# Pruned attention: reciprocals on the diagonal of the transposing product, a norm's finish on GpSimd, more tile copies on VectorE

## The chip, the cores and the metric

The kernel runs on one core of a Trainium2 chip. The metric is the device time of one execution in microseconds (us). Engines: PE is TensorE (PEld its weight loads), DVE is VectorE, ACT is ScalarE, POOL is GpSimd, SP issues transfers. A difference under about 0.5% (10 us) can't be told from none here.

## The reference

Two decoder layers on x [8, 512, 256], with experts and recurrent and masked attention in them. The change lies in one part, the pruned cross attention of the first layer (16 heads of 16 columns, 128 heads over the 8 batches), and in the layer norm and the routing behind it:

```
def _pruned_attention(q, k, v):
    scores = einsum('bhqd,bhkd->bhqk', q, k) / sqrt(16)
    scores = softmax(scores, axis=-1)
    keep = int(512 * 0.9)                      # 460 of 512 columns
    col_sum = sum(scores, axis=2)
    _, idx = top_k(col_sum, keep)
    mask = zeros.at[idx].set(1.0)
    return einsum('bhqk,bhkd->bhqd', scores * mask, v)

x = layernorm(x + pruned_attention(...) @ Wo.T + bo)
probs = softmax(x @ Wr); w_topk, e_topk = top_k(probs, 2)   # then 8 experts of 1024 places
```

All of it is in float32 but the product q k, which is bf16.

## The kernel before, in words

Four stages follow each other. The one that the change touches, attention with routing, runs from about 303 to 1110 us of the profiled execution. Its loop takes the 128 heads in turn, from about 305 to 975 us: head n = 16 b + 8 u + h is head h of group u of batch b. Every engine has its program written out by hand in that loop, and counting semaphores tie the engines together. So the order of the work on an engine is fixed, and an instruction that waits holds all behind it.

One head goes through this chain, over three turns of the loop:

1. PE: `scores` (L1337), bf16, into the PSUM buffers `ps_s[0]` and `ps_s[1]`, two tiles each.
2. DVE: `maxima` (L1066), one per buffer; ACT: exp (L971), four of 128 x 512 into `probs` in SBUF, each with the row's sum.
3. DVE: `reciprocal` of the sums (L1060), one turn later, in the turn of the next head.
4. POOL: `normalize` (L905), four of 128 x 512, in place in `probs`.
5. PE: `turn` (L1350), another turn later, 16 transposes of 128 x 128, four to a tile of `ps_t`.
6. `copy_tile`, four of 128 x 512 for a head, PSUM to `probT` in SBUF, each with the column sums: DVE (L736) takes tile t of the turn h of a group where (h, t) is in `BY_VECTOR`, ACT (L738) takes the rest.
7. A turn of the group later: the column sums go through PE, DVE searches the smallest 52 by rounds of eight (L1087, L1095), masks the values, and PE multiplies (L1323).

Behind this loop's heads hangs the work of earlier batches, put at fixed (u, h): POOL adds the bias `bo` to x (`add_bias`, L914) in (1, 5); DVE adds the attention's output (`add`, L1112) at the end of the turns (1, 6) and (1, 7), `stats` in (0, 0); POOL takes the root (`root`, L892) in (0, 1) ahead of that head's `normalize`; DVE finishes the norm (`finish`, L1134: four of 128 x 256, minus mean, times the root) in (0, 2) ahead of nothing but the next head's maxima; `places` (L1192 to L1213) are worked out at the end of (0, 1) from the fourth batch on.

The turn of the loop on DVE begins with these calls:

```
for n in range(LAST):
    b, u, h, g = place_of(n)
    maxima(n, 0)
    reciprocal(n - 1)
    copy_tile(dve, n, 0)
    ...
    maxima(n, 1)
    copy_tile(dve, n, 1)
    copy_tile(dve, n, 2)
    search(g - 1, h, (1, 2, 3) if h == HU - 1 else (1, 2))
    copy_tile(dve, n, 3)
```

Of the kernel before, what the change touches and what calls it, by code (L numbers as in the profile page):

```python
# [10 lines left out]
ALU = mybir.AluOpType  # L11
# [625 lines left out]
def stage_attend_route(nc, a, route_w, route_i, route_s, early, late, k):  # L637
# [9 lines left out]
    BY_VECTOR = ((0, 1), (1, 1), (2, 0), (3, 0), (5, 1))  # L647
    LAST = N + 2
    with ExitStack() as ctx:
        r = Room(nc, ctx, "xa")  # L650
        probT = [room[:, :].rearrange("p (j t s) -> p j t s", t=T, s=S) for room in (early, late)]
        probs = [r.sb(f"probs{u}", [P, T, S]) for u in range(NP)]
        q = [r.sb(f"q{u}", [NK, CH, S], BF16) for u in range(2)]
# [9 lines left out]
        left = r.sb("left", [HU, S])  # L663
        warm = r.sb("warm", [P, 1])
        m8 = r.sb("m8", [HU, 8])
        kept = r.sb("kept", [HU, S])
# [5 lines left out]
        xsT = r.sb("xsT", [P, DH, 2, P])  # L672
# [188 lines left out]
        def _(pool):  # L861
# [38 lines left out]

            def normalize(n):
                pool.wait_ge(rinv_up, n + 1)
                apart(pool, past_pool)
                for t in range(T):
                    ins = pool.tensor_scalar(probs[n % NP][:, t, :], probs[n % NP][:, t, :], rinv[n % 2][:, t:t + 1], 1.0,  # L905
                                             ALU.mult, ALU.mult)
                ins.then_inc(norm_up, 1)
# [8 lines left out]
            for n in range(LAST):  # L916
# [10 lines left out]
                if b >= 2 and (u, h) == (0, 1):  # L927
                    mean_square(b - 2)
# [15 lines left out]
            root(B - 1)  # L944
            mean_square(B - 1)
# [15 lines left out]
        def _(act):  # L961
# [13 lines left out]
            def turned_rows(b, i, dst, src):  # L975
                act.wait_ge(xt_up, 2 * b + i + 1)
                if dst is xsT:
                    wait(act, xT_st, 32 * b + 16 * i)
                    act.wait_ge(fn_st, 16)
                else:  # L980
# [7 lines left out]
            def turned_output(g):  # L988
                act.wait_ge(vals_up, g + 1)
                wait(act, y_up, 2 * (g // 2))  # L990
                act.activation(oT[:, g % 2, :], ps_v[:, :], ACT.Copy).then_inc(oT_up, 1)
# [51 lines left out]
        def _(dve):  # L1043
# [87 lines left out]
            def finish(b):  # L1131
                dve.wait_ge(scale_up, b + 1)
                for t in range(T):
                    ins = dve.tensor_scalar(x_in[b % 2][:, t, :], x_in[b % 2][:, t, :], mv[:, t, 0:1], scale[:, t:t + 1],  # L1134
                                            ALU.subtract, ALU.mult)
                ins.then_inc(fin_up, 1)

# [102 lines left out]
            for n in range(LAST):  # L1240
# [19 lines left out]
                if b >= 2 and (u, h) == (0, 2):  # L1260
                    finish(b - 2)
# [14 lines left out]
            finish(B - 2)  # L1276
# [22 lines left out]
            finish(B - 1)  # L1299
# [15 lines left out]
        def _(pe):  # L1315
# [25 lines left out]
            def turn(m, t):  # L1341
# [7 lines left out]
                for i in range(T):  # L1349
                    ins = pe.transpose(ps_t[t % 2][:, i * P:(i + 1) * P], probs[m % NP][:, i, t * P:(t + 1) * P], ident[:, :])  # L1350
                ins.then_inc(t_up, 1)

            def masks(g):
# [9 lines left out]
                for t in range(T):  # L1363
                    ins = pe.transpose(ps_m[:, t * HU:(t + 1) * HU], kept[:, t * P:(t + 1) * P], ident[0:HU, 0:HU])
# [1189 lines left out]
```

## Time and profile before

| what | value |
|---|---|
| median of 3 runs | 2052.47 us (2051.48 to 2060.23) |
| profiled execution: its time | 2057.51 us |
| profiled execution: span of the trace | 2055.5 us |
| busy over the whole span | PE 1844.1, DVE 1249.7, ACT 976.9, POOL 615.1 us |

The shares of the whole span mix stages with different limits; the loop over the heads is about a third of it, and what matters in it is read below stretch by stretch. From the fourth batch on, a batch takes 85.2 to 85.4 us and looks like the one before it, so one such period (718.98 to 804.35 us here) is looked at closely. In a timeline an arrow in brackets names what ended the idle time ahead of a row.

### The profile page before, as it was taken

The page shows a single profiled execution, that of the slowest core. Times are in us where ns is not written, and L with a number is a line of the kernel's source. Part 1 is how long each engine was busy: PE and PEld are TensorE (multiplying, and loading weights), DVE is VectorE, ACT ScalarE, POOL GpSimd, SP SyncE. Part 2 cuts the span into 40 slices and gives each one's busy share as a digit, 9 for nine tenths or more (in the row PEclk, how much of TensorE's full clock was granted, in tenths as well). Part 3 has the DMA queues.
Part 4 walks back from the last instruction along what each step waited for, and adds up shares of the span by engine and source line. Part 5 has one row for each costly group of instructions (what it writes and reads, how often), then busy time and mean ns, then how long its engine had stood idle before and what let it go on. Part 6 is the DMA issues. An engine that isn't in the chain of part 4 may idle for free. (4 is left out here: it accounts for less than half of the span.)

```text
span 2055.5 us, 26201 instructions
## 1 busy us (share of the span) xinstructions
PE 1844.1 (90%) x8441; PEld 1084.2 (53%) x8441; DVE 1249.7 (61%) x2929; ACT 976.9 (48%) x2532; POOL 615.1 (30%) x795
## 2 busy tenths in 40 slices
PE   7897667889898888988879999999789999999997
PEld 5554344455445444445445556565455566556553
DVE  2584336888899899998611211221567667765655
ACT  4334349998898998989222111111232223222210
POOL 2000006555566666766430001000433213301100
PEclk9998878999999999999989999999899999999999
DMA  5245642122131222311762343431411201100000
GB/s 205 93 150 184 200 154 66 46 63 73 37 104 60 80 78 56 100 60 49 235 198 81 122 134 123 148 108 62 154 57 37 66 21 47 47 11 16 11 11 21
DMA packets 163800, 183.24 MB, mean 89 GB/s; under 512 B 19380, under 2 KB 143531, under 8 KB 162640
## 3 DMA queue, kind: packets, MB, share of 16 engines
q1 hardware_dynamic: 157520, 165.39, 25.4%
q0 software_dynamic: 6144, 16.18, 2.5%
q8 instruction: 68, 1.11, 0.2%
q14 instruction: 68, 0.56, 0.1%
HBM read 118.95 MB, written 63.18 MB: 89 GB/s over the span
## 5 line engine op out<-in xcount | busy, mean ns | idle before, releaser
L905 POOL TENSOR_SCALAR xa_probs<-xa_probs,xa_small 128x512 f32<-128x512 f32 x512 | 344.8, 690 | 245.2 <-DVE xa_small L1060 245.2
L971 ACT ACTIVATE xa_probs<-xa_ps_s,xa_small 128x512 f32<-128x512 f32 x512 | 358.8, 734 | 40.2 <-DVE xa_small L1066 36.3
L1066 DVE TENSOR_REDUCE xa_small<-xa_ps_s 128x2 f32<-128x1024 f32 x256 | 309.1, 1208 | 43.7 <-PE xa_ps_s L1337 43.6
L1350 PE MATMUL xa_ps_t<-xa_ident,xa_probs 128*128 128x128 f32 x2048 | 309.9, 285 | 17.1 <-DVE early L736 7.1
L1350 PEld LDWEIGHTS xa_ps_t<-xa_ident,xa_probs 128*128 128x128 f32 x2048 | 231.2, 143 | 152.8 <-ACT early L738 43.8
L2404 PE MATMUL ta_ps_e<-late,ta_x5T 128*128 128x512 f32 x512 | 244.7, 614 | 1.8 <-DVE ta_acc L2154 1.7
L1337 PE MATMUL xa_ps_s<-xa_k,xa_q 96*128 96x512 bf16 x496 | 153.1, 391 | 53.2 <-ACT xa_probs L971 51.4
L2154 DVE SCALAR_TENSOR_TENSOR ta_acc<-ta_ps_e,ta_gate,ta_acc 128x256 f32<-128x256 f32 x256 | 123.5, 482 | 102.9 <-PE ta_ps_e L2404 96.5
L1600 ACT ACTIVATE ex_hid<-ex_ps_g 128x512 f32<-128x512 f32 x64 | 38.2, 597 | 275.9 <-PE ex_ps_u L1697 273.0
L1651 DVE TENSOR_TENSOR ex_hid<-ex_hid,ex_ps_u 128x512 f32<-128x512 f32 x64 | 44.0, 687 | 186.0 <-ACT ex_hid L1600 183.3
L2404 PEld LDWEIGHTS ta_ps_e<-late,ta_x5T 128*128 128x128 f32 x512 | 99.0, 198 | 103.9 <-issue 88.5
L738 ACT ACTIVATE early<-xa_ps_t 128x512 f32<-128x512 f32 x216 | 133.8, 641 | 9.7 <-PE xa_ps_t L1350 9.3
L738 ACT ACTIVATE late<-xa_ps_t 128x512 f32<-128x512 f32 x216 | 133.5, 650 | 10.2 <-PE xa_ps_t L1350 10.2
L971 ACT ACTIVATION_READ_ACCUMULATOR xa_probs<-xa_ps_s,xa_small 128x1 f32 x512 | 129.6, 253 | 0.0
L1697 PE MATMUL ex_ps_g<-ex_xsT,early 128*128 128x512 f32 x256 | 121.1, 595 | 2.1 <-ACT ex_xsT L1582 2.1
L1697 PE MATMUL ex_ps_u<-ex_xsT,early 128*128 128x512 f32 x256 | 121.3, 597 | 0.0
L1707 PE MATMUL ex_ps_d<-early,ex_hid 128*128 128x256 f32 x512 | 113.4, 379 | 0.1
L1707 PEld LDWEIGHTS ex_ps_d<-early,ex_hid 128*128 128x128 f32 x512 | 96.0, 190 | 13.3 <-DVE ex_hid L1651 0.5
L1337 PEld LDWEIGHTS xa_ps_s<-xa_k,xa_q 96*128 96x128 bf16 x496 | 34.2, 99 | 124.8 <-ACT xa_probs L971 82.7
L1844 POOL DMA_INDIRECT ta_rows<-scratch_results,route_i x56 | 55.0, 981 | 90.7 <-POOLq L34 74.8
L1697 PEld LDWEIGHTS ex_ps_u<-ex_xsT,early 128*128 128x128 f32 x256 | 49.2, 192 | 62.3 <-issue 62.3
L1662 DVE COPY ex_out<-ex_ps_d 128x1024 f32<-128x1024 f32 x16 | 19.6, 1224 | 98.4 <-PE ex_ps_d L1707 98.4
(355 smaller groups left out, 3043.0 us busy)
## 6 DMA issues: line engine op xcount, KB each, us to landing
scratch_qk_parts<-front_w_all SPq DMA_DIRECT2D x16, 768.0 KB, 5.6
xa_q<-scratch_qk_parts SPq DMA_DIRECT2D x186, 64.0 KB
xa_k<-scratch_qk_parts SPq DMA_DIRECT2D x186, 64.0 KB
scratch_buf<-late SPq DMA_DIRECT2D x8, 1024.0 KB, 5.0
early<-in_L_ffn_Wg SPq DMA_DIRECT2D x16, 512.0 KB
early<-in_L_ffn_Wu SPq DMA_DIRECT2D x16, 512.0 KB
early<-in_L_ffn_Wd SPq DMA_DIRECT2D x16, 512.0 KB
ex_xs<-scratch_buf SPq DMA_DIRECT2D x16, 512.0 KB, 5.2
```

The costliest lines, as they stand in the source:

```text
L738: eng.activation(dst, src, ACT.Copy, accum_out=out).then_inc(copied[t], 1)
L905: ins = pool.tensor_scalar(probs[n % NP][:, t, :], probs[n % NP][:, t, :], rinv[n % 2][:, t:t + 1], 1.0, ALU.mult, ALU.mult)
L971: ins = act.activation(probs[n % NP][:, t, :], ps_s[j][:, t % 2, :], ACT.Exp, bias=nmax[n % 2][:, t:t + 1], accum_out=rsum[n % 2][:, t:t + 1])
L1066: dve.tensor_reduce(nmax[n % 2][:, 2 * j:2 * j + 2], ps_s[j][:, :, :], AX.X, ALU.max, negate=True).then_inc(max_up, 1)
L1337: ins = pe.matmul(ps_s[j][:, t % 2, :], q_[:, n % CH, t * P:(t + 1) * P], keys[:, n % CH, :], start=True, stop=True)
L1350: ins = pe.transpose(ps_t[t % 2][:, i * P:(i + 1) * P], probs[m % NP][:, i, t * P:(t + 1) * P], ident[:, :])
L1651: dve.tensor_tensor(hid[m % 2][:, j, :], hid[m % 2][:, j, :], ps_u[j % 2][:, :], ALU.mult).then_inc(hid_up, 1)
L1697: ins = pe.matmul(ps[:, :], wt[:, h, j * P:(j + 1) * P], xsT[u][:, h, :], start=(h == 0), stop=(h == DH - 1))
L1707: ins = pe.matmul(ps_d[:, t, :], hid[u][:, j, t * P:(t + 1) * P], wd[u][:, j, :], start=(j == 0), stop=(j == FT - 1))
L1844: pool.indirect_dma_start(out=rows[b % 2][:, n, t, :], out_offset=None, in_=a["results"], in_offset=bass.IndirectOffsetOnAxis(ap=route_i[: ...
L2154: dve.scalar_tensor_tensor(acc[c % 2][:, t, :], ps_e[n % 2][:, i, :], gate[c % 2][:, t, e:e + 1], acc[c % 2][:, t, :], ALU.mult, ALU.add). ...
L2404: ins = pe.matmul(ps_e[n % 2][:, :, :].rearrange("p e d -> p (e d)"), x5T[c % 2][:, h, t * P:(t + 1) * P], ew[:, h, e:e + 2, :].rearrange( ...
```

## The change

- **Normalising.** `normalize` no longer writes `probs`. It builds `diag[n % 2]`, four 128 x 128 tiles with the reciprocals on the diagonal (the identity times the reciprocal of each row), and waits for the turned tiles of the head before last, which read the same buffer. `turn` multiplies the exponentials by that tile in an ordinary f32 product where it transposed the normalised ones against the identity; the count of 16 to a head stays.
- **Finish.** The four instructions of `finish` move from DVE, turn (0, 2), to POOL, turn (0, 1), between that head's `normalize` and `mean_square`; for the last two batches likewise.
- **Copies.** (6, 1) joins `BY_VECTOR`, so that one of the four copies of each group's seventh turn goes from ACT to DVE, 16 in all.
- **Room.** `kept` shares a tile with `left`, and `xsT` (the turned rows for the routing) lies on the second half of `oT` (the attention's output, turned). For that ACT's `turned_rows` and every second `turned_output` wait for each other's readers.


```diff
@@ -644,12 +644,13 @@
-    BY_VECTOR = ((0, 1), (1, 1), (2, 0), (3, 0), (5, 1))
+    BY_VECTOR = ((0, 1), (1, 1), (2, 0), (3, 0), (5, 1), (6, 1))
...
+        diag = [r.sb(f"diag{u}", [P, T, P]) for u in range(2)]
...
@@ -660,16 +661,16 @@
-        left = r.sb("left", [HU, S])
+        marks = r.sb("marks", [P, S])
+        left, kept = marks[0:HU, :], marks[32:32 + HU, :]
...
-        kept = r.sb("kept", [HU, S])
...
-        xsT = r.sb("xsT", [P, DH, 2, P])
+        xsT = oT[:, 1, :].rearrange("p (h t q) -> p h t q", h=DH, q=P)
@@ -898,12 +899,18 @@
+            def finish(b):
+                pool.wait_ge(scale_up, b + 1)
+                for t in range(T):
+                    ins = pool.tensor_scalar(x_in[b % 2][:, t, :], x_in[b % 2][:, t, :], mv[:, t, 0:1], scale[:, t:t + 1],
+                                            ALU.subtract, ALU.mult)
+                ins.then_inc(fin_up, 1)
+
             def normalize(n):
                 pool.wait_ge(rinv_up, n + 1)
-                apart(pool, past_pool)
-                for t in range(T):
-                    ins = pool.tensor_scalar(probs[n % NP][:, t, :], probs[n % NP][:, t, :], rinv[n % 2][:, t:t + 1], 1.0,
-                                             ALU.mult, ALU.mult)
+                wait(pool, t_up, 4 * (n - 1))
+                for t in range(T):
+                    ins = pool.tensor_scalar(diag[n % 2][:, t, :], ident[:, :], rinv[n % 2][:, t:t + 1], 1.0, ALU.mult, ALU.mult)
                 ins.then_inc(norm_up, 1)
@@ -925,6 +932,7 @@
                 if b >= 2 and (u, h) == (0, 1):
+                    finish(b - 2)
                     mean_square(b - 2)
                 if b >= 1 and (u, h) == (1, 5):
                     add_bias(b - 1)
@@ -942,6 +950,7 @@
             root(B - 1)
+            finish(B - 1)
             mean_square(B - 1)
@@ -977,6 +986,7 @@
                 if dst is xsT:
                     wait(act, xT_st, 32 * b + 16 * i)
                     act.wait_ge(fn_st, 16)
+                    act.wait_ge(y_up, 2 * b + 2)
                 else:
                     act.wait_ge(vals_up, 2 * B - 1)
                 act.activation(dst[:, :, :, :], src[:, :, :, :], ACT.Copy).then_inc(xsT_up, 1)
@@ -988,6 +998,11 @@
             def turned_output(g):
                 act.wait_ge(vals_up, g + 1)
                 wait(act, y_up, 2 * (g // 2))
+                if g % 2:
+                    act.wait_ge(fn_st, 16)
+                    held = g - 1
+                    wait(act, xT_st, 16 * held)
+                    wait(act, lg_up, held)
                 act.activation(oT[:, g % 2, :], ps_v[:, :], ACT.Copy).then_inc(oT_up, 1)
@@ -1128,13 +1143,6 @@
-            def finish(b):
-                dve.wait_ge(scale_up, b + 1)
-                for t in range(T):
-                    ins = dve.tensor_scalar(x_in[b % 2][:, t, :], x_in[b % 2][:, t, :], mv[:, t, 0:1], scale[:, t:t + 1],
-                                            ALU.subtract, ALU.mult)
-                ins.then_inc(fin_up, 1)
@@ -1257,8 +1265,6 @@
...
-                if b >= 2 and (u, h) == (0, 2):
-                    finish(b - 2)
...
@@ -1273,7 +1279,6 @@
-            finish(B - 2)
...
@@ -1296,7 +1301,6 @@
-            finish(B - 1)
@@ -1347,7 +1351,8 @@
                 for i in range(T):
-                    ins = pe.transpose(ps_t[t % 2][:, i * P:(i + 1) * P], probs[m % NP][:, i, t * P:(t + 1) * P], ident[:, :])
+                    ins = pe.matmul(ps_t[t % 2][:, i * P:(i + 1) * P], probs[m % NP][:, i, t * P:(t + 1) * P], diag[m % 2][:, i, :],
+                                    start=True, stop=True)
                 ins.then_inc(t_up, 1)
@@ -1361,7 +1366,7 @@
-                    ins = pe.transpose(ps_m[:, t * HU:(t + 1) * HU], kept[:, t * P:(t + 1) * P], ident[0:HU, 0:HU])
+                    ins = pe.transpose(ps_m[:, t * HU:(t + 1) * HU], kept[:, t * P:(t + 1) * P], ident[32:32 + HU, 32:32 + HU])
```

On POOL, around the turn (0, 1) of a batch, where `root` and `mean_square` of the batch two before stand, the rows before are these (the names are what is written, then what is read):

```order
L905 TENSOR_SCALAR xa_probs<-xa_probs,xa_small 128x512 x16
L914 TENSOR_TENSOR xa_x_in<-xa_x_in,xa_bo 128x1024
L905 TENSOR_SCALAR xa_probs<-xa_probs,xa_small 128x512 x12
L892 TENSOR_TENSOR xa_small<-xa_small 128x4
L905 TENSOR_SCALAR xa_probs<-xa_probs,xa_small 128x512 x4
L895 TENSOR_TENSOR xa_small<-xa_small 128x4
L897 TENSOR_TENSOR xa_small<-xa_small 128x4
L899 TENSOR_TENSOR xa_small<-xa_small 128x4
```

With the change the same place reads:

```order
L913 TENSOR_SCALAR xa_diag<-xa_ident,xa_small 128x128 x16
L921 TENSOR_TENSOR xa_x_in<-xa_x_in,xa_bo 128x1024
L913 TENSOR_SCALAR xa_diag<-xa_ident,xa_small 128x128 x12
L893 TENSOR_TENSOR xa_small<-xa_small 128x4
L913 TENSOR_SCALAR xa_diag<-xa_ident,xa_small 128x128 x4
L905 TENSOR_SCALAR xa_x_in<-xa_x_in,xa_mv,xa_small 128x256 x4
L896 TENSOR_TENSOR xa_small<-xa_small 128x4
L898 TENSOR_TENSOR xa_small<-xa_small 128x4
L900 TENSOR_TENSOR xa_small<-xa_small 128x4
```

The head's normalising is four of 128 x 128 in place of four of 128 x 512, and the four rows of the finish (L905 of the changed kernel) stand behind that head's and ahead of `mean_square` and the next head's.

On DVE, in the turns (0, 1) and (0, 2) behind `places`, these rows stood around the finish:

```order
L1066 TENSOR_REDUCE xa_small<-xa_ps_s 128x2
L1060 RECIPROCAL xa_small<-xa_small 128x4
L736 TENSOR_SCALAR early,xa_colsum<-xa_ps_t 128x512
L1066 TENSOR_REDUCE xa_small<-xa_ps_s 128x2
L1134 TENSOR_SCALAR xa_x_in<-xa_x_in,xa_mv,xa_small 128x256 x4
L1066 TENSOR_REDUCE xa_small<-xa_ps_s 128x2
```

With the change the two maxima follow each other without it:

```order
L1081 TENSOR_REDUCE xa_small<-xa_ps_s 128x2
L1075 RECIPROCAL xa_small<-xa_small 128x4
L737 TENSOR_SCALAR early,xa_colsum<-xa_ps_t 128x512
L1081 TENSOR_REDUCE xa_small<-xa_ps_s 128x2 x2
L1075 RECIPROCAL xa_small<-xa_small 128x4
```

The four rows of L1134 between two maxima are gone from there; nothing takes their place.

On DVE, in the turn (1, 6), around the `add` of the first half (L1112, here writing `xa_x_in` 128 x 512), these rows stood before:

```order
L1066 TENSOR_REDUCE xa_small<-xa_ps_s 128x2
L1060 RECIPROCAL xa_small<-xa_small 128x4
L1087 MAX xa_m<-xa_left 8x8
L1066 TENSOR_REDUCE xa_small<-xa_ps_s 128x2
L1095 MATCH_REPLACE xa_left<-xa_m,xa_left 8x512
L1087 MAX xa_m<-xa_left 8x8
L1112 TENSOR_TENSOR xa_x_in<-xa_ps_m,xa_x_in 128x512
```

With the change:

```order
L1081 TENSOR_REDUCE xa_small<-xa_ps_s 128x2
L1075 RECIPROCAL xa_small<-xa_small 128x4
L1102 MAX xa_m<-xa_marks 8x8
L1081 TENSOR_REDUCE xa_small<-xa_ps_s 128x2
L737 TENSOR_SCALAR late,xa_colsum<-xa_ps_t 128x512
L1110 MATCH_REPLACE xa_marks<-xa_m,xa_marks 8x512
L1102 MAX xa_m<-xa_marks 8x8
L1127 TENSOR_TENSOR xa_x_in<-xa_ps_m,xa_x_in 128x512
```

A copy of a turned tile (L737 of the changed kernel) has come in ahead of the search's rows and of the `add`.

## Rows read from the trace of the kernel before

**Rows 1.** Busy us of each engine (x instructions), TensorE clock, DMA share, GB/s, by stretch.
```profile
341.10:378.90 37.80, 29.02 (x171) 16.50 (x171) 32.83 (x58) 37.80 (x123) 21.55 (x32) 1.00 0.17 52
462.10:548.50 86.40, 79.00 (x509) 44.57 (x509) 73.77 (x161) 78.09 (x244) 47.78 (x69) 0.94 0.20 62
718.98:735.45 16.47, 14.27 (x105) 7.55 (x106) 15.81 (x43) 12.95 (x41) 9.83 (x14) 1.00 0.06 17
735.45:764.57 29.12, 25.01 (x167) 14.55 (x165) 27.46 (x54) 28.34 (x90) 21.40 (x31) 1.00 0.35 112
764.57:773.43 8.86, 8.82 (x64) 3.97 (x65) 7.09 (x27) 8.09 (x26) 6.08 (x9) 1.00 0.21 69
773.43:798.10 24.67, 23.17 (x156) 13.25 (x155) 21.66 (x53) 23.96 (x75) 16.23 (x22) 1.00 0.24 60
...
719.00:804.35 85.35, 75.63 (x509) 42.08 (x509) 78.02 (x186) 77.65 (x243) 56.24 (x77) 1.00 0.25 75
```

**Rows 2.** Timeline from 718 us, period five: start, length, engine, line, operands, [idle before].
```profile
719.91 1.04 PE L1350 MATMUL xa_ps_t<-xa_ident,xa_probs 128*128 128x128 f32 x8
...
730.66 0.60 PE L1350 MATMUL xa_ps_t<-xa_ident,xa_probs 128*128 128x128 f32 x4
...
731.83 0.69 ACT L971 ACTIVATE xa_probs<-xa_ps_s,xa_small 128x512 f32<-128x512 f32 x1 [1.74 <-DVE xa_small L1066]
...
733.46 2.08 DVE L1134 TENSOR_SCALAR xa_x_in<-xa_x_in,xa_mv,xa_small 128x256 f32<-128x256 f32 x4
...
734.04 0.60 PE L1337 MATMUL xa_ps_s<-xa_k,xa_q 96*128 96x512 bf16 x2
...
735.45 1.21 DVE L1066 TENSOR_REDUCE xa_small<-xa_ps_s 128x2 f32<-128x1024 f32 x1
...
736.76 0.69 ACT L971 ACTIVATE xa_probs<-xa_ps_s,xa_small 128x512 f32<-128x512 f32 x1 [0.41 <-DVE xa_small L1066]
```

**Rows 3.** Timeline from 792 us, the same period, its second half.
```profile
792.98 2.69 POOL L905 TENSOR_SCALAR xa_probs<-xa_probs,xa_small 128x512 f32<-128x512 f32 x4 [2.69 <-DVE xa_small L1060]
...
795.64 2.35 POOL L914 TENSOR_TENSOR xa_x_in<-xa_x_in,xa_bo 128x1024 f32<-128x1024 f32 x1
...
798.10 0.69 DVE L1112 TENSOR_TENSOR xa_x_in<-xa_ps_m,xa_x_in 128x512 f32<-128x512 f32 x1 [2.14 <-POOL xa_x_in L914]
```

**Rows 4.** Groups of VectorE by form, 300 to 980 us: count, busy us, mean ns, idle.
```profile
L736 DVE TENSOR_SCALAR_CACHE_REDUCE late<-xa_ps_t 128x512 f32<-128x512 f32 x40 | 26.9, 674 | 6.1 <-PE xa_ps_t L1350 6.1
...
L1112 DVE TENSOR_TENSOR xa_x_in<-xa_ps_m,xa_x_in 128x512 f32<-128x512 f32 x14 | 9.6, 683 | 15.0 <-POOL xa_x_in L914 15.0
...
L1192 DVE TENSOR_SCALAR xa_half<-xa_pos 128x32 f32<-128x32 f32 x5 | 3.1, 628 | 0.0
...
L1195 DVE TENSOR_TENSOR xa_pos<-xa_pos,xa_far 128x32 f32<-128x32 f32 x5 | 2.8, 563 | 0.2
...
L1197 DVE TENSOR_TENSOR xa_pos<-xa_pos,xa_half 128x32 f32<-128x32 f32 x5 | 1.0, 192 | 0.2
```

**Rows 5.** Groups of GpSimd by form, the whole execution.
```profile
L926 POOL TENSOR_SCALAR xa_xsT<-xa_xsT,xa_pf 128x128 f32<-128x128 f32 x4 | 1.4, 372 | 0.0
```

**Rows 6.** Timeline from 753 us: two copies of ScalarE behind each other.
```profile
753.93 0.62 ACT L738 ACTIVATE early<-xa_ps_t 128x512 f32<-128x512 f32 x1
...
754.50 0.63 ACT L738 ACTIVATE early<-xa_ps_t 128x512 f32<-128x512 f32 x1
```

**Rows 7.** Timeline of TensorE at 33 us: ordinary f32 products of 128 columns.
```profile
32.90 1.95 PE L542 MATMUL front_ps_h<-late 128*128 128x128 f32 x16
34.69 1.95 PE L542 MATMUL front_ps_g<-late 128*128 128x128 f32 x16
```

**Rows 8.** Weight loads of TensorE, the costliest groups of the page: count, busy us, mean ns.
```profile
L1350 PEld LDWEIGHTS xa_ps_t<-xa_ident,xa_probs 128*128 128x128 f32 x2048 | 231.2, 143 | 152.8 <-ACT early L738 43.8
...
L1697 PEld LDWEIGHTS ex_ps_u<-ex_xsT,early 128*128 128x128 f32 x256 | 49.2, 192 | 62.3 <-issue 62.3
```

**Rows 9.** Timeline of the last batch, behind the loop over heads.
```profile
1025.34 1.37 DVE L1134 TENSOR_SCALAR xa_x_in<-xa_x_in,xa_mv,xa_small 128x256 f32<-128x256 f32 x4
```

## The prediction

> **What bounds the kernel now.** I took the stretches first, since shares of the whole span say nothing of one stage. Over one batch of 85.35 us PE is busy for 75.63, DVE 78.02, ACT 77.65 and POOL 56.24 us, with the granted clock at 1.00, which is the higher level [rows 1]. Three engines lie within 10% of the period, so none bounds all of it. Cut where the bound changes, the batch shows this [rows 1]: in the first three heads DVE has 15.81 of 16.47 us; in the next 29.12 us ACT has 28.34; then PE has 8.82 of 8.86; in the second group's last heads (24.67 us) ACT has 23.96, PE 23.17, DVE 21.66. So the reader should look for what an edit frees on the engine that bounds its own stretch, and for how soon the next engine stops it.
>
> The timelines then name two stalls that recur in each batch. At the end of DVE's stretch, DVE does the finish for 2.08 us from 733.46, while the scores that the next maxima read are over at 734.64 (734.04 + 0.60); the maxima start at 735.45, and ACT, which wants them, had been idle for 0.41 us at 736.76 and for 1.74 at 731.83 [rows 2]. In turn (1, 6) DVE's add waits 2.14 us for POOL: the head's normalising (2.69 us from 792.98) stands ahead of the bias (2.35 us from 795.64) on POOL, and the next maxima stand behind the add on DVE [rows 3]. DVE's groups give 15.0 us of that wait in all, seven times 2.14 [rows 4].
>
> **The change, part by part.** The sum is made against the profiled execution's own 2057.51 us, 5.04 us over the median of the runs; at the end it is taken off the median.
>
> *Normalising on POOL.* Four of 128 x 128 instead of 128 x 512. The trace has four such instructions elsewhere on POOL, 1.4 us for four [rows 5]; against 2.69 that is 1.29 us less for each head. Most of it buys nothing, since POOL has 56 of 85 us to do. It counts where POOL is waited for, at the add: 1.29 off 2.14. The copy that comes in ahead of that add (0.67 us on DVE [rows 4]) lies in what is left of the wait, 0.85 us, and costs nothing; if the wait were gone altogether it would cost its 0.67. The next limit is ACT in that stretch: 23.96 less one copy of 0.57 (the pitch of two behind each other [rows 6]) leaves 23.39 of 24.67, room for 1.28. PE has 1.50 of room. I take 1.27, seven times: **-8.9**. Ends: 0, if POOL's price is by instruction and not by width, and 2.14 x 7 = 15.0, if the whole wait went. The diagonals' new wait, for the turned tiles of the head before last, is met: the last of them stand on PE in the turn of the loop before the one in which DVE takes the reciprocals that POOL waits for anyway. If it were late, the bias, the scatters and `mean_square` behind it on POOL would be late too, and DVE's add with them.
>
> *First heads of a batch.* Two things leave DVE. In `places`, beside POOL's normalising, two small instructions take 628 and 563 ns, while one of the same size a little later takes 192 [rows 4]: 0.44 + 0.37 = 0.81 us that a shorter normalising should free, in the five batches that have them. I choose all of it: that normalising starts in step with the maxima ahead of places, and 1.4 us of it would be over before places begin; `root`, which then comes forward on POOL, is what POOL does now where the 192 is measured. And the finish leaves: 0.81 us of it can be had before the scores stop DVE (735.45 - 734.64), 0.41 before ACT has no idle time left [rows 2]. I take 0.50, nearer to ACT's end because ACT bounds what follows. (0.81 + 0.50) x 5, and 0.5 for the one earlier batch without places: **-7.1**. Ends: 0.41 x 6 = 2.5 and (1.74 + 0.41) x 6 = 12.9, all of ACT's idle time there. On POOL the finish takes four of 128 x 256, between 1.4 us (128 x 128) and 2.69 (128 x 512), say 2.0; it replaces 1.29 saved on that head, so the next normalising has its 5 us as before. The turned rows that wait for the finish come in turn (0, 4), and the scatters a group later.
>
> *Copies from ACT to DVE.* Sixteen, 0.57 us of ACT each. They pay where ACT bounds: in the 29.12-us stretch of the batches from the third on (six), where DVE's 27.46 + 0.67 = 28.13 stays below 29.12 - 0.57 = 28.55, and in the first three groups, before the routing begins, where ACT has 37.80 of 37.80 us and DVE 32.83 [rows 1]. 9 x 0.57 = **-5.1**. The second group's copies are in the first term. Ends: 0, if DVE with its 98% takes it back, and 16 x 0.57 = 9.1.
>
> *The products.* 2048 transposes become ordinary f32 products. Eight transposes take 1.04 us, four 0.60: 110 ns for one more [rows 2]. Ordinary f32 products of 128 columns start 1.79 us apart by sixteens: 112 ns each [rows 7]. So 2 ns each, and where a group follows a wait, a weight load of 192 in place of 143 ns shows [rows 8], 0.05 us. In the PE-bound 8.86 us some 27 products in seven groups stand: 0.05 + 0.35 = 0.4 us, six times: **+2.4**. Ends: 0, and 128 times 4 x 0.05 + 16 x 0.002 = 30 us if PE were the bound all along, which it is for a tenth of the batch.
>
> The Trainium skill speaks against this edit: by its page "FP8 and Floating Point Precision", section "TensorE Precision Notes", true FP32 takes four passes through the array. By that rule a product would cost several times a transpose, and the sum would be that of rival E below; by the row it is 112 to 110 ns, and I go by the row.
>
> *Last batch.* The finish behind the loop (1.37 us from 1025.34 [rows 9]) goes to POOL at 2.0, as above: **+0.6**, ends 0 and 1.3. The shared room for `xsT` makes ACT wait for output products and stores that lie turns back: 0, and at the dear end one head's time (5.3 us, the period over 16) in each batch, were such a store late.
>
> Sum: -8.9 - 7.1 - 5.1 + 2.4 + 0.6 = -18.1 us: 2039.4 against the profiled execution, and 2052.47 - 18.1 = 2034.4 against the median, given as **2034.0 us**.
>
> **The rivals.**
>
> *B, ACT takes half back (-5 to -13, about 2043).* ACT has 77.65 of 85.35 us [rows 1] and PE 75.63; when DVE's stalls go, each next head may meet ACT or PE at once. For it: ACT's 97% in two stretches. Against: the change takes 1.14 us from ACT in each batch.
>
> *C, POOL's price is by instruction (about 2047).* Then 128 x 128 costs nearly as much as 128 x 512, the add still waits and places stay blocked: only the copies and 2.5 of the finish come, less 2.4: -5. Against it the four rows at 372 ns [rows 5].
>
> *D, more comes (-25 to -33, about 2024).* The batch that ran at 0.94 of the clock took 86.40 us although it has no places and DVE only 73.77 busy [rows 1]; 0.06 of it is some 5 us. If products keep TensorE at its higher level where transposes did not, 5 to 10 us come on top, and the whole of the stalls. The Trainium skill's page "TensorE: Matmul & The Clock Gate", section "Part 4: PE-mode transpose", has it that the clock's full rate doesn't engage for transposes. The trace mostly disagrees: the batches with as many transposes ran at 1.00 [rows 1].
>
> *E, slower: the product takes passes.* At four times its columns' time a product would cost some 213 ns against 110, 16 x 104 = 1.66 us more for a head, where PE has (85.35 - 75.63) / 16 = 0.61 idle: 1.05 x 128 = +134, about 2187. It decides from 38 ns more for a product on. Against it the 112 ns [rows 7], of the same type, shape and engine.
>
> **How the numbers follow.** My forecast (-13 to -23 us, 2029 to 2040) has 0.55, B 0.20, C 0.08, D 0.10, E 0.04, no effect at all 0.03. The range of 2024 to 2047 leaves out E, half of D and a little of B and C, under 0.2. A change of 0.5% is 10.3 us (2042.2), about what can be told from none. Faster by more: 0.55 + 0.10 + half of B = 0.75; slower by more: E and a mishap, 0.05; same: 0.20.
>
> **What would show it.** Right: normalising of four in 1.3 to 1.5 us; the add's wait from 15.0 to about 6 us; the two rows of places near 0.2 us; maxima at once behind the scores in (0, 3); products 110 to 115 ns apart; periods near 82.6 us (85.35 - 1.27 - 1.31 - 0.57 + 0.4) and first groups shorter by about 0.6. Wrong: products over 120 ns apart, or DVE's new copies waiting for turned tiles; POOL's four over 2 us; ACT's idle time unchanged though DVE's stalls are gone.

## The result and the profile after

The changed kernel takes 2143.66 us (median of 4, 2140.89 to 2144.25) where the kernel before, run beside it, takes 2052.89: a ratio of 1.0438 (1.0417 to 1.0460), 91 us slower. The forecast was 2034, with 0.05 for slower. The profiled execution took 2144.1 us, with a span of 2142.2.

The time went into the loop over the heads. In one profiled execution of each kernel, from the first head's reciprocals to the last one's, it is 746.5 us instead of 665.1, 81.4 more; from there to the first product of the experts 105.0 instead of 99.7, 5.3 more; all that follows is within 2 us of before.

On the changed kernel's page, among the costliest groups (count, busy us and mean ns of one, then the idle time before), stand the turning products and the diagonals:

```profile
L1354 PEld LDWEIGHTS xa_ps_t<-xa_diag,xa_probs 128*128 128x128 f32 x4096 | 498.1, 192 | 66.0 <-issue 24.9
L1354 PE MATMUL xa_ps_t<-xa_diag,xa_probs 128*128 128x128 f32 x4096 | 508.7, 277 | 0.0
...
L913 POOL TENSOR_SCALAR xa_diag<-xa_ident,xa_small 128x128 f32<-128x128 f32 x512 | 180.6, 369 | 460.8 <-DVE xa_small L1075 424.9
```

The reader is to see the count. The program still calls 2048 products, 16 to a head; the trace has 4096 records, two for each f32 product, where a transpose was one of 2048 [rows 8]. The next view is the busy time of each engine in 600 us of the loop (columns as in [rows 1]: busy us with instructions in brackets, then the granted clock), and in one batch:

```profile
345.00:945.00 600.00, 599.52 (x4729) 468.66 (x4729) 475.44 (x1051) 496.19 (x1495) 224.53 (x484) 1.00 0.20 61
```

```profile
775.00:871.70 96.70, 96.69 (x766) 75.61 (x765) 77.95 (x185) 78.95 (x237) 40.48 (x81) 1.00 0.21 67
```

PE, once busy for 75.63 of 85.35 us [rows 1], is busy for 96.69 of 96.7; DVE, ACT and POOL all have idle time now, and the clock stands at its higher level. The timeline of PE shows how it is filled (start, length, engine, line, operands):

```profile
791.71 0.61 PE L1341 MATMUL xa_ps_s<-xa_k,xa_q 96*128 96x512 bf16 x2
792.15 1.95 PE L1354 MATMUL xa_ps_t<-xa_diag,xa_probs 128*128 128x128 f32 x16
793.93 0.60 PE L1341 MATMUL xa_ps_s<-xa_k,xa_q 96*128 96x512 bf16 x2
794.37 1.95 PE L1354 MATMUL xa_ps_t<-xa_diag,xa_probs 128*128 128x128 f32 x16
...
797.24 0.66 PE L1404 MATMUL xa_ps_m<-xa_ident,xa_x_in 128*128 128x128 f32 x4
```

Four products are eight records; sixteen records, eight products, take 1.95 us, the very number that ordinary products took elsewhere in the kernel before [rows 7]. Nothing waits between them. The chain that was to get shorter now waits for PE, as the grouped waits from 462 to 975 us say (total us, times, longest):

```profile
ACT late L739 <- PE xa_ps_t L1354: 52.2, 111, 1.4
DVE xa_small L1081 <- PE xa_ps_s L1341: 52.2, 84, 2.3
ACT early L739 <- PE xa_ps_t L1354: 40.9, 70, 1.4
```

What the change did on the other engines can be seen as well. On DVE (grouped by form, 300 to 980 us: count, busy us, mean ns, idle before) the add of the attention's output no longer waits for POOL, and the two small rows of `places` are short:

```profile
L1127 DVE TENSOR_TENSOR xa_x_in<-xa_ps_m,xa_x_in 128x512 f32<-128x512 f32 x12 | 8.3, 692 | 2.5 <-PE xa_ps_m L1392 2.5
...
L1203 DVE TENSOR_TENSOR xa_pos<-xa_pos,xa_far 128x32 f32<-128x32 f32 x5 | 1.0, 192 | 0.2
...
L1200 DVE TENSOR_SCALAR xa_half<-xa_pos 128x32 f32<-128x32 f32 x5 | 0.9, 176 | 0.0
```

They answer to 15.0 us of waiting, 563 and 628 ns before [rows 4]. On POOL, in turn (0, 1) of a batch, the four diagonals take 1.42 us as forecast; the four of the finish take 4.82:

```profile
781.05 1.42 POOL L913 TENSOR_SCALAR xa_diag<-xa_ident,xa_small 128x128 f32<-128x128 f32 x4 [3.39 <-DVE xa_small L1075]
782.46 4.82 POOL L905 TENSOR_SCALAR xa_x_in<-xa_x_in,xa_mv,xa_small 128x256 f32<-128x256 f32 x4
787.26 1.03 POOL L896 TENSOR_TENSOR xa_small<-xa_small 128x4 f32<-128x4 f32 x1
...
788.71 1.41 POOL L913 TENSOR_SCALAR xa_diag<-xa_ident,xa_small 128x128 f32<-128x128 f32 x4
```

And behind the loop, in the last batch, PE waits for that finish, while DVE's last row ahead of the finish's end is over at 1109.59:

```profile
1108.22 4.85 POOL L905 TENSOR_SCALAR xa_x_in<-xa_x_in,xa_mv,xa_small 128x256 f32<-128x256 f32 x4
...
1113.12 1.11 PE L1404 MATMUL xa_ps_m<-xa_ident,xa_x_in 128*128 128x128 f32 x4 [5.75 <-POOL xa_x_in L905]
```

### The profile page after: what moved, and what is told of

It reads as the page before. It is cut to its first block and busy times, and to the rows that moved or that the text cites. A ratio compares the mean times of both kernels' runs of the same rounds, so it can differ in the third digit from the quotient of the medians.

```text
span 2142.2 us, 30315 instructions
## 1 busy us (share of the span) xinstructions
PE 2002.8 (93%) x10489; PEld 1347.4 (63%) x10489; DVE 1253.0 (58%) x2929; ACT 985.9 (46%) x2500; POOL 489.2 (23%) x827
## 3 DMA queue, kind: packets, MB, share of 16 engines
q8 instruction: 84, 1.38, 0.3%
## 5 line engine op out<-in xcount | busy, mean ns | idle before, releaser
L1354 PEld LDWEIGHTS xa_ps_t<-xa_diag,xa_probs 128*128 128x128 f32 x4096 | 498.1, 192 | 66.0 <-issue 24.9
L1354 PE MATMUL xa_ps_t<-xa_diag,xa_probs 128*128 128x128 f32 x4096 | 508.7, 277 | 0.0
L980 ACT ACTIVATE xa_probs<-xa_ps_s,xa_small 128x512 f32<-128x512 f32 x512 | 348.5, 696 | 2.9 <-DVE xa_small L1081 2.9
L913 POOL TENSOR_SCALAR xa_diag<-xa_ident,xa_small 128x128 f32<-128x128 f32 x512 | 180.6, 369 | 460.8 <-DVE xa_small L1075 424.9
L739 ACT ACTIVATE late<-xa_ps_t 128x512 f32<-128x512 f32 x208 | 124.2, 601 | 73.4 <-PE xa_ps_t L1354 72.2
L739 ACT ACTIVATE early<-xa_ps_t 128x512 f32<-128x512 f32 x208 | 125.7, 612 | 59.8 <-PE xa_ps_t L1354 59.0
L1341 PE MATMUL xa_ps_s<-xa_k,xa_q 96*128 96x512 bf16 x496 | 148.8, 381 | 0.5 <-ACT xa_probs L980 0.4
L980 ACT ACTIVATION_READ_ACCUMULATOR xa_probs<-xa_ps_s,xa_small 128x1 f32 x512 | 111.4, 217 | 0.0
L1702 PEld LDWEIGHTS ex_ps_g<-ex_xsT,early 128*128 128x128 f32 x256 | 48.6, 190 | 56.6 <-issue 55.8
L1102 DVE MAX8 xa_m<-xa_marks 8x8 f32<-8x512 f32 x112 | 75.1, 670 | 5.1
```

The lines of the kernel that those rows point to most:

```text
L739: eng.activation(dst, src, ACT.Copy, accum_out=out).then_inc(copied[t], 1)
L913: ins = pool.tensor_scalar(diag[n % 2][:, t, :], ident[:, :], rinv[n % 2][:, t:t + 1], 1.0, ALU.mult, ALU.mult)
L980: ins = act.activation(probs[n % NP][:, t, :], ps_s[j][:, t % 2, :], ACT.Exp, bias=nmax[n % 2][:, t:t + 1], accum_out=rsum[n % 2][:, t:t + 1])
L1102: dve.max(m8[:, :], left[:, :]).then_inc(pick, 1)
L1341: ins = pe.matmul(ps_s[j][:, t % 2, :], q_[:, n % CH, t * P:(t + 1) * P], keys[:, n % CH, :], start=True, stop=True)
L1354: ins = pe.matmul(ps_t[t % 2][:, i * P:(i + 1) * P], probs[m % NP][:, i, t * P:(t + 1) * P], diag[m % 2][:, i, :], start=True, stop=True)
```

## The experiments

Each ran beside the kernel before on the same chip; ratios are to it, with the 95% interval.

**The products left, the two moves undone.** The finish is DVE's again and (6, 1) is out; the diagonals, the products and the shared room stay.

```diff
-    BY_VECTOR = ((0, 1), (1, 1), (2, 0), (3, 0), (5, 1), (6, 1))
+    BY_VECTOR = ((0, 1), (1, 1), (2, 0), (3, 0), (5, 1))
...
-                    finish(b - 2)
                     mean_square(b - 2)
...
+                if b >= 2 and (u, h) == (0, 2):
+                    finish(b - 2)
```

> The change with its finish put back on DVE and (6, 1) taken out of BY_VECTOR again: only the diagonals, the products and the shared room are left. Theory P (each f32 product is two instructions of some 112 ns, not one, and PE becomes the bound of the loop): as slow as the change, 2143 us, between 2135 and 2152, since work moved between DVE, ACT and POOL changes nothing where PE is full. Theory W (a new wait is to blame: of POOL for the turned tiles, of ACT for the readers of the shared room): also near 2143, so this run does not tell the two apart. Theory F (the finish on POOL, now 1214 ns for one of 128x256, holds POOL and all behind it): back to about 2050.

Measured: 2144.74 us, 1.0442 (1.0424 to 1.0461). The finish and the copies change nothing of the changed kernel's time that the runs can tell (in the profiled executions its loop is 746.5 us with them and 750.7 without): where PE is full, work that moves between the others has hardly an effect. Theory F is out as the cause of the 91 us.

**The products undone, the two moves left.**

```diff
-                wait(pool, t_up, 4 * (n - 1))
-                for t in range(T):
-                    ins = pool.tensor_scalar(diag[n % 2][:, t, :], ident[:, :], rinv[n % 2][:, t:t + 1], 1.0, ALU.mult, ALU.mult)
+                for t in range(T):
+                    ins = pool.tensor_scalar(probs[n % NP][:, t, :], probs[n % NP][:, t, :], rinv[n % 2][:, t:t + 1], 1.0, ALU.mult, ALU.mult)
...
-                    ins = pe.matmul(ps_t[t % 2][:, i * P:(i + 1) * P], probs[m % NP][:, i, t * P:(t + 1) * P], diag[m % 2][:, i, :],
+                    ins = pe.transpose(ps_t[t % 2][:, i * P:(i + 1) * P], probs[m % NP][:, i, t * P:(t + 1) * P], ident[:, :])
```

> The change with its first part undone: POOL normalises the probabilities in place and PE transposes them as before; the finish on POOL, the sixth copy on DVE and the shared room stay. Theory P: PE has room again, and of the forecast only the finish (0.5 x 6) and the copies (5.1) are left: about 2044, between 2036 and 2053. Theory W for ACT's waits on the shared room: 2100 or more. Theory F: 2100 or more, and the finish on POOL would stand ahead of normalisings that DVE's chain waits for.

Measured: 2078.92 us, 1.0113 (1.0096 to 1.0131). The products are most of the loss, but I had expected a gain here and got 1.1% more: a second term was wrong, and the run with the finish alone, below, finds it.

**Diagonals built, tiles turned plainly.** Only the last pair of lines of the diff above.

> The whole change, but PE turns the tiles by plain transposes against the identity; the diagonals are still built and waited for, and so nothing is normalised in this run. Theory P: the forecast's sum without its term for the products, 2052.5 - 20.5 = 2032 us, between 2024 and 2044. Theory W: POOL's wait for the turned tiles and ACT's waits for the shared room are all still there, so it stays near 2143.

Measured: 2047.26 us, 0.9958 (0.9941 to 0.9975). All new waits are in this run, POOL's for the turned tiles and ACT's for the shared room, and it is no slower than the kernel before: theory W is out. It falls 3 us outside what I had expected at the slow end. Its loop takes 648.6 us, 16.5 less than before, where the forecast's terms for the loop without the products had 21.1; behind the loop 4.5 are given back (104.2 to 99.7). DVE's groups in this run:

```profile
L1127 DVE TENSOR_TENSOR xa_x_in<-xa_ps_m,xa_x_in 128x512 f32<-128x512 f32 x14 | 9.7, 692 | 1.3 <-POOL xa_x_in L921 0.5
...
L1203 DVE TENSOR_TENSOR xa_pos<-xa_pos,xa_far 128x32 f32<-128x32 f32 x6 | 1.2, 204 | 0.2
...
L1200 DVE TENSOR_SCALAR xa_half<-xa_pos 128x32 f32<-128x32 f32 x6 | 1.1, 188 | 0.0
```

What is missing can be found from one head's reciprocals on DVE to the next head's. In the sixth batch the span that holds `places` went from 5.68 to 4.87 us and the one that had held the finish from 4.93 to 4.17, 1.57 us for the two (the fourth, the seventh and the eighth batch are alike). But the fourth span of the batch went from 4.40 to 5.48: POOL, busy with the finish, builds the next diagonals 3.75 us after their reciprocals, and PE waits for them.

```profile
722.53 4.83 POOL L905 TENSOR_SCALAR xa_x_in<-xa_x_in,xa_mv,xa_small 128x256 f32<-128x256 f32 x4
...
725.03 0.17 DVE L1075 RECIPROCAL xa_small<-xa_small 128x4 f32<-128x4 f32 x1
...
728.78 1.41 POOL L913 TENSOR_SCALAR xa_diag<-xa_ident,xa_small 128x128 f32<-128x128 f32 x4
...
730.25 0.66 PE L1354 MATMUL xa_ps_t<-xa_ident,xa_probs 128*128 128x128 f32 x4 [1.57 <-POOL xa_diag L913]
```

Over the batch's first seven spans 0.1 us of the gain is left.

**Products in two bytes.** Exponentials and diagonals in float16, the rest as in the change.

```diff
-        diag = [r.sb(f"diag{u}", [P, T, P]) for u in range(2)]
+        diag = [r.sb(f"diag{u}", [P, T, P], mybir.dt.float16) for u in range(2)]
+        raw = [probs[u][:, 0:T // 2, :].bitcast(mybir.dt.float16).rearrange("p j (h s) -> p (j h) s", s=S) for u in range(NP)]
...
-                    ins = act.activation(probs[n % NP][:, t, :], ps_s[j][:, t % 2, :], ACT.Exp,
+                    ins = act.activation(raw[n % NP][:, t, :], ps_s[j][:, t % 2, :], ACT.Exp,
```

> The whole change, but the exponentials and the diagonals are written in float16, so that the product has operands of two bytes. Theory P (it is the f32 operands that make two instructions of one product, not the product itself): one instruction a product again, PE off the bound, 2032 us or better, between 2015 and 2040. Rival (an ordinary product costs more than a transpose whatever the type, by its weight load or its two instructions): above 2100.

Measured: 2048.12 us, 0.9961 (0.9944 to 0.9978): 16 us more than expected, yet 95 below the change. On PE, eight and four such products:

```profile
700.16 0.61 PE L1355 MATMUL xa_ps_t<-xa_diag,xa_probs 128*128 128x128 f16 x8
...
701.73 0.40 PE L1355 MATMUL xa_ps_t<-xa_diag,xa_probs 128*128 128x128 f16 x4
```

One record each, and four more of them cost 0.21 us: 53 ns each, where an f32 product is two records of 112 ns and a transpose one of 110 [rows 2]. So it is the type that makes the product dear; whether the 112 ns of an f32 record are the product's own or those of the weight load that each record has, no run separates. What the shorter products freed may have come back in part through the clock:

```profile
400.00:500.00 100.00, 81.95 (x586) 38.27 (x584) 87.29 (x174) 92.33 (x288) 37.07 (x88) 0.84 0.21 61
500.00:600.00 100.00, 81.86 (x617) 37.21 (x621) 88.92 (x220) 89.71 (x281) 45.31 (x95) 0.89 0.23 69
600.00:700.00 100.00, 78.84 (x608) 36.78 (x601) 92.08 (x215) 91.81 (x288) 45.74 (x95) 0.93 0.25 76
```

The granted clock stood at 0.84 to 0.93 in these stretches, with PE busy for 79 to 82 us of a hundred; in the run with plain turns it was 0.97 to 1.00 there. The scores' products took 445 ns in place of 388:

```profile
L1342 PE MATMUL xa_ps_s<-xa_k,xa_q 96*128 96x512 bf16 x496 | 177.5, 445 | 65.7 <-ACT xa_probs L981 64.2
```

```profile
L1341 PE MATMUL xa_ps_s<-xa_k,xa_q 96*128 96x512 bf16 x496 | 151.7, 388 | 45.7 <-ACT xa_probs L980 45.5
```

The loop took 655.9 us, 7.3 more than with plain turns. No run holds the clock while it changes the products, so how much of that is the clock's is not shown.

**The same with the finish on DVE.** The diff is that of the first run, for the finish.

> The change with exponentials and diagonals in float16, and the finish back on DVE. Against the same with the finish on POOL (2048): behind the loop the 4.9 us of POOL become 1.4 of DVE, some 3.5 to 4.5 less; in the loop DVE has its 2 us back, of which 0.5 a batch was to count, 3 more, and POOL's diagonals wait for nothing: about 2046, between 2038 and 2052. If it is 2040 or less, the finish on POOL cost in the loop too.

Measured: 2048.52 us, 0.9965 (0.9953 to 0.9977), no different from the one before it. In the profiled executions the loop took 3.4 us more (659.3 to 655.9) and the part behind it 5.3 less (98.5 to 103.9). That agrees with 3.0 for the finish in the loop, lost again behind it; but it is one execution of each, at granted clocks of 0.83 and 0.85 over the loop.

**The sixth copy alone.** The first line of the first diff, the other way, on the kernel before.

> The kernel before with (6, 1) in BY_VECTOR and nothing else. By the forecast's term for the copies: 9 x 0.57 = 5.1 us less, about 2050 where the kernel before has 2055 beside it, between 2045 and 2053. Rival (DVE, at 98% of the stretch with the copy in it, takes it back, and in turn (1, 6) the copy lies in a wait anyway): 2055, within 3.

Measured: 2051.72 us against 2054.61, 0.9978 (0.9965 to 0.9991), 2 to 7 us less: the term of 5.1 lies in that. The loop is 4.7 less in the profiled executions (660.4 us), but 3.0 of it are the third batch, which ran at a granted clock of 0.94 before [rows 1] and at 1.00 here. The batches behind show the copies themselves: in four of five the span from reciprocals to reciprocals that gains by the first group's copy is 3.72 us in place of 4.32, 0.60 where the term had 0.57, and the one around the second group's copy and the add stays at 7.23: there the copy lies in the wait, as forecast.

**The finish alone on POOL.** The kernel before with the finish on POOL and the shared room.

```diff
                 if b >= 2 and (u, h) == (0, 1):
+                    finish(b - 2)
                     mean_square(b - 2)
```

> The kernel before with the finish on POOL and the shared room, without diagonals, products or the sixth copy. The run without products had a finish of 1213 ns for each instruction, 4.9 us a batch where the forecast had 2.0, and PE waited for normalisings up to 4.5 us. Theory F (the finish holds POOL, and the normalising behind it comes too late for PE): about 2083, between 2075 and 2092, since the copies' gain is missing here. If ACT's new waits on the shared room were the cause instead, ACT's idle time would name output products or stores, and not PE's tiles.

Measured: 2087.31 us, 1.0157 (1.0138 to 1.0176). In the timeline of all engines the rows are POOL's finish, POOL's next normalising and the PE that waits for it:

```profile
743.05 4.83 POOL L905 TENSOR_SCALAR xa_x_in<-xa_x_in,xa_mv,xa_small 128x256 f32<-128x256 f32 x4
...
749.30 2.69 POOL L913 TENSOR_SCALAR xa_probs<-xa_probs,xa_small 128x512 f32<-128x512 f32 x4
...
752.04 0.66 PE L1355 MATMUL xa_ps_t<-xa_ident,xa_probs 128*128 128x128 f32 x4 [4.24 <-POOL xa_probs L913]
```

PE is idle for 4.24 us here, and for about as long once in each batch from the third on. ACT's waits name PE's tiles, not the shared room. Here the normalising is still 2.7 us and POOL has no slack behind the finish; in the change a full PE hides the same 4.8, and with plain turns the diagonals' 1.4 us left 1.57 of the wait.

**What the finish's price comes from.** The same, with the constant 1.0 for the root's column.

```diff
-                    ins = pool.tensor_scalar(x_in[b % 2][:, t, :], x_in[b % 2][:, t, :], mv[:, t, 0:1], scale[:, t:t + 1],
+                    ins = pool.tensor_scalar(x_in[b % 2][:, t, :], x_in[b % 2][:, t, :], mv[:, t, 0:1], 1.0,
                                             ALU.subtract, ALU.mult)
```

> The run with the finish alone on POOL (2087), but the finish subtracts the mean and multiplies by the constant 1.0 instead of by the root's column, so the rows stay unscaled in this run. Theory (the second operand that is one value for each partition makes the instruction dear on POOL): it falls from 1213 to some 450 ns, as the 369 to 372 ns of 128x128 and 690 of 128x512 with one such operand have it, and the whole to about 2055, between 2048 and 2062. Rival (the width, or the subtraction): it stays near 1200 ns and 2087.

Measured: 2084.92 us, 1.0177 (1.0153 to 1.0201). POOL's groups, first of the run with both columns, then of this one:

```profile
L913 POOL TENSOR_SCALAR xa_probs<-xa_probs,xa_small 128x512 f32<-128x512 f32 x496 | 333.8, 689 | 233.0 <-DVE xa_small L1076 232.7
...
L905 POOL TENSOR_SCALAR xa_x_in<-xa_x_in,xa_mv,xa_small 128x256 f32<-128x256 f32 x24 | 29.0, 1213 | 0.0
```

```profile
L905 POOL TENSOR_SCALAR xa_x_in<-xa_x_in,xa_mv 128x256 f32<-128x256 f32 x24 | 27.1, 1140 | 0.0
```

The second column is worth 73 of 1213 ns: my theory falls. A multiplication of twice the width takes 689 ns, so width isn't it either, nor is it DVE's work beside it, as DVE is idle through most of the 4.85 us in the change's last batch. The subtraction is what is left of what I can name, but it was not tried by itself, so that stays open.

**The bias ahead of the normalising.** On the kernel before, POOL's bias of turn (1, 5) goes ahead of that turn's normalising: the stall that the first term aimed at, taken away with no product.

```diff
+                if b >= 1 and (u, h) == (1, 5):
+                    add_bias(b - 1)
                 if n < N:
                     normalize(n)
...
-                if b >= 1 and (u, h) == (1, 5):
-                    add_bias(b - 1)
```

> The kernel before with one call moved on POOL: the bias of turn (1, 5) goes ahead of that turn's normalising, not behind it. It takes away the add's wait of 2.14 us in seven batches with no product and no diagonal. If DVE's wait is what sets the end there, up to 15.0 us less; if ACT with its 0.71 us of room in that stretch stops it, 7 x 0.71 = 5.0 less. I expect between: 2046 beside 2055, from 2040 to 2050. Rival (the normalising is now 2.35 us later and PE waits for it): 2055 or more.

Measured: 2038.11 us against 2054.61, 0.9925 (0.9910 to 0.9941), faster than both kernels and 2 us below my range: some 16 us less, 12 to 18 by the interval. The loop of the profiled execution is 647.1 us, 18.0 less, of which 4.9 are the third batch, at a granted clock of 1.00 where it had 0.94 before [rows 1]. POOL's timeline there:

```profile
771.24 2.70 POOL L905 TENSOR_SCALAR xa_probs<-xa_probs,xa_small 128x512 f32<-128x512 f32 x4 [1.70 <-DVE xa_small L1060]
773.90 2.36 POOL L914 TENSOR_TENSOR xa_x_in<-xa_x_in,xa_bo 128x1024 f32<-128x1024 f32 x1
776.62 2.70 POOL L905 TENSOR_SCALAR xa_probs<-xa_probs,xa_small 128x512 f32<-128x512 f32 x4 [0.37 <-DVE xa_small L1060]
```

The bias fits into what was idle time on POOL, and the normalising behind it waits 0.37 us for its reciprocals anyway. DVE's add and the rows of `places`:

```profile
L1112 DVE TENSOR_TENSOR xa_x_in<-xa_ps_m,xa_x_in 128x512 f32<-128x512 f32 x14 | 9.3, 667 | 0.0
...
L1192 DVE TENSOR_SCALAR xa_half<-xa_pos 128x32 f32<-128x32 f32 x6 | 2.9, 488 | 0.0
```

The add waits no more; `places` still stand beside a normalising of 2.7 us, partly. The span from reciprocals to reciprocals around the add goes from 7.23 to 5.00 us in each of seven batches, 15.6 in all. Before, ACT was idle behind that add, and here it is not:

```profile
800.01 0.69 ACT L971 ACTIVATE xa_probs<-xa_ps_s,xa_small 128x512 f32<-128x512 f32 x1 [2.04 <-DVE xa_small L1066]
```

**Both small gains together.** The bias ahead and the sixth copy, on the kernel before.

> The kernel before with the bias ahead of the normalising in turn (1, 5) and (6, 1) in BY_VECTOR. If the two gains stand in different stretches they add up: 2054.6 - 16.5 - 2.9 = 2035, between 2029 and 2040. If ACT's room was what the bias gained already in the second group, the copy adds only its 9 first-group places: the same within the noise. Rival (the sixth copy on DVE now lies ahead of an add that no longer waits, and costs 7 x 0.67 = 4.7 us): 2038 to 2043.

Measured: 2041.63 us against 2056.70, 0.9920 (0.9903 to 0.9937). The interval overlaps that of the bias alone, so the times don't tell whether the two add up. The trace does: the span around the add is 5.61 us in every batch, where it is 5.00 with the bias alone and 7.23 with the copy alone. So the copy, which cost nothing while the add waited, costs 0.61 seven times once the wait is gone: the rival that I had named.

**A quarter and a half of the products.** In the change, the first one (two) of a head's four tiles by products, the rest by plain transposes.

```diff
-                    ins = pe.matmul(ps_t[t % 2][:, i * P:(i + 1) * P], probs[m % NP][:, i, t * P:(t + 1) * P], diag[m % 2][:, i, :],
-                                    start=True, stop=True)
+                    ins = pe.matmul(ps_t[t % 2][:, i * P:(i + 1) * P], probs[m % NP][:, i, t * P:(t + 1) * P],
+                                    diag[m % 2][:, i, :] if t < 1 else ident[:, :], is_transpose=t >= 1, start=True, stop=True)
```

> The whole change, but only the first of a head's four tiles is turned by products with the diagonals (four products); the other three are plain transposes, so three quarters of the probabilities stay without normalising. Theory P with a threshold: four more instructions of 112 ns are 0.45 us a head, less than PE's idle 0.61, so nearly nothing on the 2047 of plain transposes: 2047 to 2058. Rival (each product costs in proportion, wherever PE stands): 2047 + 96 / 4 = 2071.

> As the run with a quarter, with two of four tiles turned by products, half of the probabilities without normalising. Theory P with a threshold: 0.90 us a head against 0.61 idle, so the bound is met: 2047 + (0.90 - 0.61) x 128 = 2084, between 2065 and 2095, and PE busy for over 98% of the loop. Rival (in proportion): 2095.

Measured: 2051.10 us, 0.9968 (0.9949 to 0.9987), and 2061.88, 1.0028 (1.0010 to 1.0045). In steps of a quarter the ratio goes 0.9958, 0.9968, 1.0028 and, with all, 1.0438: not in proportion, a threshold, but it lies further out than PE's idle time had said (I expected 2084 for the half). The same 600 us of the loop, with no products, a quarter and a half:

```profile
345.00:945.00 600.00, 535.52 (x3617) 302.67 (x3619) 540.87 (x1233) 556.99 (x1726) 264.26 (x562) 0.99 0.24 70
```

```profile
345.00:945.00 600.00, 562.52 (x3999) 354.99 (x3998) 531.50 (x1212) 549.12 (x1689) 261.42 (x550) 0.99 0.23 69
```

```profile
345.00:945.00 600.00, 584.83 (x4411) 411.74 (x4411) 528.34 (x1193) 547.12 (x1677) 258.93 (x545) 1.00 0.23 69
```

PE's busy time is 535.52, 562.52, 584.83, and 599.52 with all of them. The loops take 648.6, 660.9, 667.2 and 746.5 us for 128 heads, so the 600 us hold fewer heads each time, and PE is busy for 4.52, 4.84, 5.08 and 5.83 us a head. Four more records of 112 ns a head would be 0.45; the first four raised it by 0.32, the next by 0.24, the last eight by 0.75. So part of PE's busy time was no work that it had to do. A likely reason can be read from the timeline of the change above: a group of two scores has 0.61 us, but the next group starts 0.44 behind its start, and a group of 16 has 1.95, but the next starts 1.78 behind it. The last 0.17 us of a group are covered when work stands behind it, and count as busy when none does. That this is the whole difference is not shown.

## Why the prediction was wrong, point by point

**The products: the step that failed.** The forecast had +2.4 us, from "sixteens" of ordinary products 1.79 us apart [rows 7]: 112 ns each. The sixteen were records. That loop of the program issues eight products a group (two times four), and each f32 product is two records, so a product costs 224 ns, twice a transpose's 110. The row was right and was divided by the wrong count; the program's own loop, or its 192 records for 96 products, would have told. With it the forecast would have read 16 more records of 112 ns, 1.79 us, for each head. From the run with plain turns to the change the loop grew by 746.5 - 648.6 = 97.9 us, 0.76 a head. Of the 1.79 us, 0.76 came onto the path, 0.54 went into time that PE's records had shown as idle, and 0.49 into time that they had shown as busy.

The Trainium skill's page "FP8 and Floating Point Precision", section "TensorE Precision Notes", with its four passes for true FP32, had it right, and the row agrees once it is counted rightly: 224 ns against 53 for the float16 product of the same shape is 4.2. I had set the rule aside on a misread row.

**Rival E had the mechanism and nearly the price** (213 ns, measured 224), with a chance of 0.04. Its time, 2187, was too high because PE's room was taken as period less busy time, 0.61 us a head; by the loops, with PE full in the change, it was 1.79 - 81.4 / 128 = 1.15 before it.

**Normalising on POOL (-8.9)** holds, where PE has room to show it. The price is 369 ns for one and 1.4 us for four, and the add's wait for POOL is gone. With plain turns the span around the add is 5.85 us in place of 7.23: 1.38 a batch, where the sum had 1.27. But the cap by ACT's and PE's busy time within that stretch was no cap: with the bias moved ahead the whole wait went, 2.23 a batch, since the maxima behind the add release ACT, whose idle time of 2.04 us behind the stretch went too. In the change a full PE hides all of it.

**First heads of a batch (-7.1).** `places` came out as forecast: 176 and 192 ns in place of 628 and 563. With plain turns both gains are there, 1.57 us in the sixth batch for the 1.31 of the sum. The finish on POOL was mis-sized: 2.0 us taken between two rows of multiplications, 4.8 measured. It isn't an instruction that those rows bound. So it was wrong that the next normalising has its time as before: PE waits for it, and 0.1 us of the gain is left.

**Copies (-5.1).** Each is worth about what the term said, 0.60 for 0.57; the sum of them is too small to be told well by the times. **Last batch (+0.6)** was mis-sized by the same finish: 4.85 us in place of 1.37, beyond the far end of 1.3 more. The stretch behind the loop is 4.5 us longer with plain turns. In the change it is 5.3 longer, but 4.0 of that are there with the finish on DVE too (103.8 us in the first run), so there it isn't mainly the finish.

**The shared room and POOL's new wait** cost nothing that can be seen: the run with plain turns has both, and ACT has no idle time ahead of its turned rows in that run's loop.

**D, the clock.** The page "TensorE: Matmul & The Clock Gate" of the Trainium skill, section "Part 4: PE-mode transpose", has it that the clock's full rate doesn't engage for transposes. Here they stand among other products, so no run shows what transposes alone would do. Stretches with them ran at 0.94 and at 1.00 [rows 1], the f32 products that left PE no gap at 1.00, and the float16 products, which are no transposes, at 0.84 to 0.93. So the level didn't follow the kind of instruction. Nor did it follow PE's busy share alone: the float16 run has 0.84 beside 82 us of a hundred and 0.93 beside 79, and the kernel before 0.94 beside 79.00 of 86.40 us and 1.00 beside 75.63 of 85.35 [rows 1]. What sets it stays open.

## What to carry to other kernels

Before a row prices an operation, divide its count by the calls that the program makes: an f32 product and an f32 transpose of the same shape read alike in a trace and differ by two records to one. Idle time of PE by its busy records was a lower bound on its room here (0.61 us a head by the records, 1.15 by the loops), and a stall at the head of a chain was worth its whole length, though the engines in its stretch seemed to have less room; where a wait on an in-order queue is the trouble, try the order of the queue first, since one call moved ahead gave some 16 us here for nothing. A price is only bounded by rows of the same operation: multiplications told nothing of a subtraction with a multiplication on POOL.

## What the runs showed of the hardware

- An f32 product of 128 x 128 by 128 columns takes two records 112 ns apart; the transpose of f32 one of 110; the float16 product one of 53 (at a granted clock of 1.00).
- On POOL, subtracting and multiplying 128 x 256 took 1213 ns, multiplying 128 x 512 took 689; on DVE the four instructions of the finish took 2.08 us in place of 4.8 [rows 2].
- With float16 products, where PE was busy for 79 to 82 us of a hundred, the granted clock was 0.84 to 0.93 from 400 to 700 us, where plain turns had 0.97 to 1.00 and PE 89 to 91; the other products were longer too, 445 ns for the scores in place of 388. What this cost in time is not shown.
